# A three-layer transformer on 8 cores: long TensorE tasks of the attention loops are cut into pieces and laid at given steps

## The chip, the cores and the metric

The kernel runs as one program on the 8 NeuronCores of one Trainium2 chip. Four cores share a batch. Each core computes the attention of its whole batch in the first two layers and the results of its own quarter of the tokens in the third. The metric is device time of the slowest core in microseconds. Engines are named as in the profile: PE is TensorE (PEld its weight loads), DVE is VectorE, ACT is ScalarE, POOL is GpSimd and SP is SyncE, which here only issues DMAs.

## The reference

The reference first rotates the input, then applies three transformer layers, which the kernel numbers 0, 1 and 2. All that the change touches is the attention of each layer, here that of layer 1 (two batches of 1024 tokens, 288 channels, 16 heads of 18):

```python
xn = _ln(x, 1e-06) * (1 + sc_msa[:, None, :]) + sh_msa[:, None, :]
qkv = (xn @ w_qkv + b_qkv).reshape(B, N, 3, H, hd)
q, k, v = (qkv[:, :, 0], qkv[:, :, 1], qkv[:, :, 2])
q = _ln(q, 1e-05, qn_g, qn_b)          # layer 1 alone
k = _ln(k, 1e-05, kn_g, kn_b)          # layer 1 alone
attn = jax.nn.softmax(jnp.einsum('bqhd,bkhd->bhqk', q, k) * scale, axis=-1)
o = jnp.einsum('bhqk,bkhd->bqhd', attn, v).reshape(B, N, C)
```

Layers 0 and 2 are the same without the two norms of q and k. Behind each attention come a projection, a residual sum and a feed-forward network (with four experts in layer 0).

## The kernel before

**Units and parts.** A group of four heads, padded to 32 rows each, is a unit n (0 to 3). Queries are taken in halves of 512 columns, keys in two tiles of 512. A part g is one half of one unit, so layers 0 and 1 have eight parts: unit n is parts 2n and 2n + 1. Layer 2 has 256 queries, so four parts of half the width.

**The loop.** A part has 8 steps, one for each 128 keys. In step `at`, PE does the scores of step at + 1 (`scores`, L1275, two pairs of matmuls into the four banks `psS`), ACT takes their exponentials (`exps`, L969, two of 128x1024), and PE multiplies the probabilities of step `at` with the values (`weigh`, L1289, into `psO`). The program of PE is strictly in order. In a step it is: a pair of scores, a third of the step's tasks, a pair of scores, a third of the tasks, `weigh`, the last third.

**The tasks beside the loop.** They prepare what later parts need, and finish earlier parts. Each fills one PSUM bank and is emptied by one engine:

- `max`: one score tile of 128 queries by 512 keys, of which DVE takes the row maximum (L1249 on PE, L1109 on DVE). A part has 32 of them, done one part ahead; then comes `turn` (L1252, L1113), which turns the maxima into a row that four DMAs of SP put under the queries.
- `qk`: a tile of q or k of the next unit, 7 matmuls of 128x512 (L1174). ACT empties it with two activations, in layer 0 into the staged tile and `t32` (L1028, L1029), in layer 1 into `cen` and `sq` (L1012, L1013).
- `var`, `recip`, `spread` (layer 1 alone): head variances of all four tiles, 16 matmuls of 4 columns (L1229), copied by DVE (L1096). ACT takes the root, which needs a table load, and the next exponential needs another. DVE takes the reciprocal (L1099). `spread` (L1168, 16 matmuls for each tile) lays it over the rows, DVE multiplies (L1103), ACT adds the bias (L1028, L1029).
- `sums` and `outs`: row sums and normalisation of the part that has just ended (L1256 and L1115; L1168 and L1118).
- `v`: a tile of values.

**Banks.** Beside the loop there are three banks, `psM`, used in turn; in the opening, which runs before the first step, there are seven. PE waits before a task until the engine that empties the bank's last user is done. ACT does its tasks of step at after the exponentials of step at + 1, and `take` (L977), the copy of `psO` at a part's end, stands before them.

**Order.** The class `Plan` writes the order out by rules: `shift` has the maxima of each step, `beside` the other tasks, and `merge` spreads one among the other. Every engine walks through the same list. Units 1 to 3 are projected in the parts before them: in layer 0 the four `qk` of units 2 and 3 stand at steps 15, 17, 18 and 19, and in layer 1 at steps 11 to 14, with `var` and `recip` at 15 and two `spread` each at 17 and 18. Steps are counted from the start of the loop, and the numbers are those for unit 2; unit 3 has the same 16 steps later. Unit 1 is done in the opening and in the first steps.

Of the kernel before, what the change touches and what calls it, by code (L numbers as in the profile page):

```python
# [590 lines left out]
BY_ACT = ("xT", "qk", "v")  # L591


class Plan:
# [10 lines left out]
    def __init__(self, norm, queries):  # L605
# [4 lines left out]
        self.tiles = [("q", c, self.width) for c in range(self.halves)] + [("k", c, CH) for c in range(CPB)]  # L610
# [21 lines left out]
        beside = [[] for _ in range(self.parts * TPB)]
        for t, value in enumerate(values[ahead:]):
            beside[t].append(value)
        for n in range(1, 1 if self.few else QUADS):
            start = (n - 1) * self.halves * TPB
            for i, t in enumerate(p[n]):
                if norm and n == 1:
                    if i < cut + 2:
                        continue  # L640
                    at = start + (i - cut - 2) // 2
                elif norm:
                    at = start + (i - cut - 1 if i < cut else (-1, -1, 1, 1, 2, 2)[i - cut])
                elif n == 1:
                    if i < 2:
                        continue
                    at = start + 2 * (i - 2)
                else:
                    at = start - 1 if i < 1 else start + (TPB - lead) * i // len(p[n])
                (beside[at] if at >= 0 else opening).append(t)  # L650
# [1292 lines left out]
```

How the kernel before makes its waits and increments, by code:

```python
        @block.gpsimd  # L92
        def _(pool):
            pool.memset(ident[:, :], 0.0)
            pool.memset(sumrow[:, :], 0.0)
            pool.memset(eps[:, 0:1], LN_EPS)
            pool.memset(eps[:, 1:2], QK_EPS)
            pool.memset(blocks[:, :], 1.0 / HD).then_inc(made, 1)
            pool.wait_ge(made, 1)
            pool.affine_select(out=ident[:, :], in_=ident[:, :], compare_op=ALU.not_equal, fill=1.0,
                               base=0, pattern=[[-1, P]], channel_multiplier=1)
            pool.affine_select(out=sumrow[:, :], in_=sumrow[:, :], compare_op=ALU.not_equal, fill=1.0,
                               base=-SUMCOL, pattern=[[-HP, 4]], channel_multiplier=1)
            b = blocks[:, :].rearrange("p (a m) -> p a m", a=4)
            pool.affine_select(out=b, in_=b, compare_op=ALU.is_ge, fill=0.0,
                               base=0, pattern=[[-HP, 4], [0, HP]], channel_multiplier=1).then_inc(made, 1)
            pool.wait_ge(made, 2)
            pool.affine_select(out=b, in_=b, compare_op=ALU.is_ge, fill=0.0,
                               base=HD - 1, pattern=[[HP, 4], [0, HP]], channel_multiplier=-1).then_inc(made, 1)
            pool.wait_ge(made, 3)
            pool.affine_select(out=b, in_=b, compare_op=ALU.is_ge, fill=0.0,
                               base=HD - 1, pattern=[[0, 4], [-1, HP]], channel_multiplier=0).then_inc(made, 1)
            pool.wait_ge(made, 4)
```

## Time and profile before

| | |
|---|---|
| median of 3 runs | 1324.8 us (1313.07 to 1345.38) |
| the profiled execution, its own time | 1309.89 us |
| its span on the slowest core (core 1) | 1308.1 us |
| spans of the eight cores | 1299.4 to 1308.1 us |
| loop of layer 0, parts 0 to 7 | 189.15 to 405.75 us |
| loop of layer 1, parts 0 to 7 | 775.36 to 1021.15 us |
| loop of layer 2, parts 0 to 3 | 1203.2 to 1258.3 us |
| busy in the span | PE 87%, DVE 60%, ACT 49%, POOL 21% |

Times in rows are microseconds from the start of the span. A part of the loop is measured here from the start of its first exponential to that of the next part's. The exponential of a step starts soon after its scores, which PE does one step ahead, so the stretch between the first exponentials of steps k and k + 1 shows PE's step k - 1.

### The profile page before, as it was taken

Reading aid. Unit: us, or ns where it says so; the run is one execution under the profiler, and the core shown is the slowest. Engines: PE = TensorE matmul, PEld = TensorE weight load, DVE = VectorE, ACT = ScalarE, POOL = GpSimd, SP = SyncE. Lnnn points to the kernel's source line nnn. Section 1 sums busy time; section 2 is a strip of 40 time slices with the busy share of each in tenths; the row PEclk is TensorE's granted clock in tenths of the full one; section 3 lists DMA queues with packets and bytes.
Section 4 is the critical chain, followed back from the end, with each engine's and each line's share of the span. In section 5 each row is a group of like instructions: output and inputs, shape, how many; then the busy total and the mean of one; then the engine's idle time right before and its main releaser. Section 6 shows DMA issues by size and latency. Waiting matters only on the chain. (4 is left out here: it accounts for less than half of the span.)

```text
span 1308.1 us, 20448 instructions; the slowest of 8 cores (1299.4 to 1308.1 us)
## 1 busy us (share of the span) xinstructions
PE 1139.7 (87%) x7449; PEld 745.8 (57%) x7449; DVE 786.7 (60%) x1993; ACT 636.2 (49%) x1006; POOL 271.3 (21%) x345
## 2 busy tenths in 40 slices
PE   5996789899988699999997999999999559799975
PEld 3454653444335588898987764544533338775535
DVE  6887868776862625745437568566584172465823
ACT  3333436565665243333335436566666324364662
POOL 2000300001100366938001101010100050048023
PEclk9999899999998699999998879989799779999887
DMA  7631021210203042020000110102020401013210
GB/s 174 170 103 38 11 60 28 60 42 24 58 4 102 17 168 95 1 96 1 1 1 1 29 36 23 43 6 60 6 61 1 127 21 53 1 34 94 73 66 10
DMA packets 20936, 65.30 MB, mean 50 GB/s; under 512 B 6952, under 2 KB 11032, under 8 KB 18916
## 3 DMA queue, kind: packets, MB, share of 16 engines
q1 hardware_dynamic: 18208, 59.56, 16.3%
q0 software_dynamic: 2304, 3.54, 1.1%
q8 instruction: 60, 0.98, 0.3%
q10 hardware_dynamic: 324, 0.89, 0.3%
q14 instruction: 40, 0.33, 0.1%
HBM read 42.55 MB, written 0.33 MB: 33 GB/s over the span
## 5 line engine op out<-in xcount | busy, mean ns | idle before, releaser
L1109 DVE TENSOR_REDUCE n_stats<-a_psM 128x1 f32<-128x512 f32 x522 | 332.1, 684 | 105.4 <-PE a_psM L1249 86.1
L969 ACT ACTIVATE a_shared<-a_psS 128x1024 f32<-128x1024 f32 (+1 forms) x320 | 285.1, 938 | 163.3 <-PE a_psS L1275 162.6
L1249 PE MATMUL a_psM<-a_kh,a_qz 64*128 64x512 f32 x470 | 169.8, 481 | 19.1 <-DVE n_stats L1109 10.6
L1779 DVE TENSOR_TENSOR g_gl<-g_g,g_gh 128x512 fp32r<-128x512 f32 (+1 forms) x99 | 75.2, 762 | 181.5 <-ACT g_g L1747 181.2
L1289 PE MATMUL a_psO<-a_shared,a_v 128*32 128x512 f32 (+1 forms) x1280 | 164.8, 589 | 0.8 <-ACT a_shared L969 0.7
L1275 PE MATMUL a_psS<-a_qr,a_kr 55*128 55x512 f32 (+1 forms) x640 | 152.5, 421 | 11.4 <-DMA a_qr<-a_mh 5.3
L1249 PEld LDWEIGHTS a_psM<-a_kh,a_qz 64*128 64x128 f32 x470 | 69.6, 191 | 154.7 <-DVE n_stats L1109 122.6
L1275 PEld LDWEIGHTS a_psS<-a_qr,a_kr 55*128 55x128 f32 x640 | 84.1, 197 | 42.5 <-ACT a_shared L969 22.5
L1746 ACT ACTIVATE g_gh<-g_psU,f_b1e 128x512 fp32r<-128x512 f32 (+1 forms) x63 | 41.6, 660 | 104.4 <-PE g_psU L1808 104.4
L1823 PE MATMUL g_psA<-f_W2H,g_gh 128*128 128x288 f32 x234 | 70.1, 300 | 4.2 <-DVE g_gl L1779 3.9
L936 POOL MEMSET a_kr<- 128x2048 f32 x8 | 14.4, 1813 | 279.9 <-POOLq L79 147.7
L1823 PE MATMUL g_psA<-f_W2L,g_gh 128*128 128x288 f32 x234 | 69.5, 297 | 0.0
L1823 PE MATMUL g_psA<-f_W2H,g_gl 128*128 128x288 f32 x234 | 69.3, 296 | 0.0
L1476 POOL TENSOR_TENSOR f_W1L<-f_raw,f_W1H 128x288 fp32r<-128x288 f32 x24 | 21.0, 909 | 195.8 <-ACT f_W L1580 195.8
L1746 ACT ACTIVATE g_gh<-g_psU,g_b1e 128x512 fp32r<-128x512 f32 x36 | 24.8, 690 | 71.3 <-PE g_psU L1808 71.3
L1180 PE MATMUL a_psO<-ident 128*128 128x128 f32 x256 | 39.8, 313 | 20.1 <-PEq L79 20.1
L1556 PE MATMUL p_ps<-early_wp,room 128*128 128x288 f32 x144 | 44.0, 470 | 14.8 <-DVE early_wp L1464 11.4
L1808 PE MATMUL g_psU<-f_XH,f_W1H 128*128 128x512 f32 (+1 forms) x126 | 39.7, 398 | 15.1 <-ACTq L1736 15.1
L946 POOL TENSOR_TENSOR a_ql<-a_sq,a_qh 128x512 fp32r<-128x512 f32 x8 | 10.1, 1277 | 197.7 <-ACT a_sq L1029 197.7
L1109 DVE TENSOR_REDUCE n_stats<-a_psS 128x1 f32<-128x512 f32 x54 | 34.3, 682 | 27.9 <-PE a_psS L1243 13.9
L1289 PEld LDWEIGHTS a_psO<-a_shared,a_v 128*32 128x32 f32 x1280 | 26.0, 110 | 42.5 <-issue 31.0
L1180 PEld LDWEIGHTS a_psO<-ident 128*128 128x128 f32 x256 | 37.2, 226 | 21.9 <-issue 21.8
(326 smaller groups left out, 2338.7 us busy)
## 6 DMA issues: line engine op xcount, KB each, us to landing
r_wc<-in_w_cond SPq DMA_DIRECT2D x6, 1741.5 KB
f_raw<-in_w SPq DMA_DIRECT2D x5, 1728.0 KB, 7.8
f_raw<-in_w SPq DMA_DIRECT2D x6, 1296.0 KB, 10.9
room<-in_wqkv SPq DMA_DIRECT2D x3, 2304.0 KB, 9.6
a_qr<-a_qh SPq DMA_DIRECT2D x64, 72.0 KB
a_kr<-a_kh SPq DMA_DIRECT2D x56, 72.0 KB
a_qz<-a_qh SPq DMA_DIRECT2D x64, 36.0 KB
a_qr<-a_ql SPq DMA_DIRECT2D x32, 72.0 KB
```

Source lines behind the costliest of these rows:

```text
L969: act.activation(probs[kt % 2][:, 2 * pr:2 * pr + 2, :], psS[:, 2 * pr:2 * pr + 2, 0:QW], ACT.Exp, scale=SCALE).then_inc(ex, 1)
L1109: r = dve.tensor_reduce(mx[:, h * TPW + t, c:c + 1], ps, AX, ALU.max)
L1180: pe.matmul(psO[:, 0:P], k["ident"][:, :], k["ident"][:, :], start=True, stop=True)
L1249: r = pe.matmul(ps, qz[n % 2][rows, h % 2, t * P:(t + 1) * P], kh[unit % 2][rows, keys], start=True, stop=True)
L1275: r = pe.matmul(psS[:, h, 0:QW], kr[n % STACKS][rows, h // 2, kt * P:(kt + 1) * P], qr[n % STACKS][rows, h // 2, half * QW:(half + 1) * QW ...
L1289: r = pe.matmul(psO[HP * h:HP * (h + 1), 0:QW], v[:, kt, n * P + HP * h:n * P + HP * (h + 1)], probs[kt % 2][:, h, :], start=(kt == 0), st ...
L1476: r = pool.tensor_tensor(W1L[:, f, cols], ff.raw1[:, f, cols], W1H[:, f, cols].bitcast(F32), ALU.subtract)
L1556: r = pe.matmul(ps[:, n % 4, 0:C], o, wpg[:, q, :], start=(q == 0), stop=(q == QUADS - 1))
L1746: act.activation(gh[:, g % GS, :], psU[:, g % GS, 0:ch], func, bias=bias)
L1779: dve.tensor_tensor(gl[:, g % GS, :], g32[:, g % GS, :], gh[:, g % GS, :].bitcast(F32), ALU.subtract).then_inc(glow, 1)
L1808: r = pe.matmul(psU[:, g % GS, 0:ch], lhs, rhs, start=(a == 0), stop=(a == len(terms) - 1))
L1823: r = pe.matmul(psA[:, t, 0:C], lhs[:, h % GS, cols], rhs[e % 2][:, kt, :], start=(kt == 0 and a == 0), stop=(kt == KT - 1 and a == 2))
```

## The change

Tasks may be cut into pieces. `PIECES_OF` gives the number: a `qk` of 7 matmuls goes in 2, 2 and 3, a `var` (now one task for each tile, 4 matmuls) in 2 and 2, and `sums` and `outs` each in two halves. The function `place` puts each piece at a step. A bank is chosen when the first piece begins, as the one among those not held whose last user ended longest ago, and it is held until the last piece has ended. Only then are DVE and ACT told, and their lists have the task at the place of its last piece. The tiles of a unit go in the order q0, k0, k1, q1 where they went q0, q1, k0, k1, and the first half's maxima wait for the first three alone. Steps of the `qk` are now, with the same count, 15 and 16, 16 and 17, 19, 20 and 21 in layer 0 (units 2 and 3), and 7, 8, 11 and 12 in layer 1, the `var` at 13 to 16, `recip` at 16 and one `spread` at each of 17 to 20.

```diff
+PIECES_OF = {"qk": 3, "var": 2, "sums": 2, "outs": 2}
...
-        self.tiles = [("q", c, self.width) for c in range(self.halves)] + [("k", c, CH) for c in range(CPB)]
+        self.tiles = [("q", 0, self.width)] + [("k", c, CH) for c in range(CPB)] + [("q", c, self.width) for c in range(1, self.halves)]
...
+        def place(at, task, pieces=None):
+            pieces = PIECES_OF.get(task[0], 1) if pieces is None else pieces
+            for i, a in enumerate(at if isinstance(at, tuple) else (at,) * pieces):
+                beside[a].append((task, i, pieces))
...
+            s = (n - 1) * self.halves * TPB
+            if norm:
+                if n > 1:
+                    for j, at in enumerate(((s - 9, s - 9, s - 9), (s - 8, s - 8, s - 8), (s - 5, s - 5, s - 5), (s - 4, s - 4, s - 4))):
+                        place(at, p[n][j])
+                    for j in range(cut):
+                        place((s - 3 + j, s - 3 + j), p[n][cut + j])
+                    place(s, p[n][2 * cut])
+                for j, at in enumerate((0, 0, 1, 2) if n == 1 else (1, 2, 3, 4)):
+                    place(s + at, p[n][2 * cut + 1 + j])
+            elif n == 1:
+                place((s, s, s + 1), p[n][2])
+                place((s + 3, s + 3, s + 4), p[n][3])
+            else:
+                place((s - 1, s - 1, s), p[n][0])
+                place((s, s + 1, s + 1), p[n][1])
+                place((s + 3, s + 3, s + 3), p[n][2])
+                place((s + 4, s + 4, s + 5), p[n][3])
+        for g in range(self.parts):
+            place((g + 1) * TPB + 1, ("sums", g, 0))
+            place((g + 1) * TPB + 2, ("outs", g, 0))
...
+    def begin(self, task):
+        if task[0] not in ("recip", "xlow"):
+            age = lambda b: self.use[self.last_in[b]] if b in self.last_in else b - 99
+            bank = min((b for b in range(self.rooms) if b not in self.held), key=age)
+            self.held.add(bank)
+            self.bank[task], self.room_of[task] = bank, self.last_in.get(bank)
...
+        def last_of(half):
+
+            return NT - 1 if half else CPB
...
-                    for j in range(NT):
-                        for t in range(TPC):
-                            at = 4 * (TPC * j + t)
-                            r = pe.matmul(ps[:, at:at + 4], sq[:, j, t * P:(t + 1) * P], k["blocks"][:, 0:P:HP], start=True, stop=True)
+                    if piece == 0:
+                        after(pe, "qk", n, e)
+                    for t in share(TPC):
+                        r = pe.matmul(ps[:, 4 * t:4 * t + 4], sq[:, e, t * P:(t + 1) * P], k["blocks"][:, 0:P:HP], start=True, stop=True)
...
-                            wait_high(pe, unit, NT - 1)
+                            wait_high(pe, unit, last_of(half))
```

The order on PE around the variances of layer 1 before the change, steps 15 and 16, from the maximum ahead of the block (`a_psS<-a_qr,a_kr` are scores, `a_psM<-a_kh,a_qz` maxima, `a_psM<-blocks,a_sq` variances, `a_psO<-a_shared,a_v` is `weigh`):

```order
L1249 MATMUL a_psM<-a_kh,a_qz 128x512
L1229 MATMUL a_psM<-blocks,a_sq 128x4 x16
L1275 MATMUL a_psS<-a_qr,a_kr 128x512 x2
L1249 MATMUL a_psM<-a_kh,a_qz 128x512
L1289 MATMUL a_psO<-a_shared,a_v 32x512 x4
L1249 MATMUL a_psM<-a_kh,a_qz 128x512 x2
```

The same engine after the change, steps 14 and 15 of layer 1:

```order
L1291 MATMUL a_psM<-a_kh,a_qz 128x512
L1271 MATMUL a_psM<-blocks,a_sq 128x4 x2
L1320 MATMUL a_psS<-a_qr,a_kr 128x512 x2
L1291 MATMUL a_psM<-a_kh,a_qz 128x512
L1271 MATMUL a_psM<-blocks,a_sq 128x4 x2
L1334 MATMUL a_psO<-a_shared,a_v 32x512 x4
L1291 MATMUL a_psM<-a_kh,a_qz 128x512 x2
L1320 MATMUL a_psS<-a_qr,a_kr 128x512 x2
L1291 MATMUL a_psM<-a_kh,a_qz 128x512
L1271 MATMUL a_psM<-blocks,a_sq 128x4 x2
L1320 MATMUL a_psS<-a_qr,a_kr 128x512 x2
L1291 MATMUL a_psM<-a_kh,a_qz 128x512
```

The block of 16 matmuls has become eight pieces of 2 over four steps, each with a maximum on either side.

On PE again, a whole step with a `qk` in layer 1 after the change and the head of the next (steps 7 and 8, in which there were only scores, maxima and `weigh`):

```order
L1320 MATMUL a_psS<-a_qr,a_kr 128x512 x2
L1253 MATMUL a_psM<-a_XH,n_WH 128x512 x2
L1291 MATMUL a_psM<-a_kh,a_qz 128x512
L1320 MATMUL a_psS<-a_qr,a_kr 128x512 x2
L1253 MATMUL a_psM<-a_XL,n_WH 128x512 x2
L1291 MATMUL a_psM<-a_kh,a_qz 128x512
L1334 MATMUL a_psO<-a_shared,a_v 32x512 x4
L1253 MATMUL a_psM<-a_XH,a_WL 128x512 x2
L1253 MATMUL a_psM<-a_X,n_W 128x512
L1291 MATMUL a_psM<-a_kh,a_qz 128x512 x2
L1320 MATMUL a_psS<-a_qr,a_kr 128x512 x2
L1253 MATMUL a_psM<-a_XH,n_WH 128x512 x2
```

By the rule in `begin` the `qk` of the last row goes into the bank that the `qk` above it has just left, since its two neighbours have been used since.

On ACT, the end of part 1 of layer 0 and what follows, before the change (`a_u` is `take`, `a_qh` and `a_t` empty a `qk`):

```order
L969 ACTIVATE a_shared<-a_psS 128x1024 x16
L977 ACTIVATE a_u<-a_psO 128x512
L1028 ACTIVATE a_qh<-a_psM,a_bqk 128x512
L1029 ACTIVATE a_t<-a_psM,a_bqk 128x512
L969 ACTIVATE a_shared<-a_psS 128x1024 x4
```

And after it:

```order
L1012 ACTIVATE a_shared<-a_psS 128x1024 x16
L1020 ACTIVATE a_u<-a_psO 128x512
L1012 ACTIVATE a_shared<-a_psS 128x1024 x2
L1071 ACTIVATE a_qh<-a_psM,a_bqk 128x512
L1072 ACTIVATE a_t<-a_psM,a_bqk 128x512
```

The first `qk` of unit 2 is emptied one pair of exponentials behind `take`, and no longer straight behind it.

## Rows read from the trace of the kernel before

**Rows 1.** Spans and mean granted TensorE clock, core 1.

```profile
core 1: 1308.1 us, clock 0.928
```

**Rows 2.** The page: busy time of each engine, and the granted clock in 40 slices.

```profile
PE 1139.7 (87%) x7449; PEld 745.8 (57%) x7449; DVE 786.7 (60%) x1993; ACT 636.2 (49%) x1006; POOL 271.3 (21%) x345
...
PEclk9999899999998699999998879989799779999887
```

**Rows 3.** Exponentials (L969) by part: stretch, length, busy (x), granted clock, DMA, GB/s.

```profile
189.15:220.95 31.80, 15.85 (x16) 0.89 0.04 9
...
245.75:279.72 33.97, 15.73 (x16) 1.00 0.11 25
...
304.45:339.58 35.13, 15.74 (x16) 0.95 0.02 6
...
775.36:812.30 36.94, 15.91 (x16) 0.91 0.03 6
812.30:843.63 31.33, 15.68 (x16) 1.00 0.26 61
843.63:883.65 40.02, 17.12 (x17) 0.83 0.02 6
...
915.00:954.67 39.67, 17.12 (x17) 0.83 0.03 7
954.67:979.28 24.61, 15.51 (x16) 1.00 0.33 78
```

**Rows 4.** DVE in the loop of layer 0, groups by line and shape.

```profile
L1109 DVE TENSOR_REDUCE n_stats<-a_psM 128x1 f32<-128x512 f32 x221 | 140.0, 684 | 45.6 <-PE a_psM L1249 45.0
```

**Rows 5.** Timeline of PE in a plain step, part 5 of layer 0.

```profile
351.46 0.50 PE L1249 MATMUL a_psM<-a_kh,a_qz 64*128 64x512 f32 x2
...
353.17 1.06 PE L1289 MATMUL a_psO<-a_shared,a_v 128*32 128x512 f32 x8
354.16 0.50 PE L1249 MATMUL a_psM<-a_kh,a_qz 64*128 64x512 f32 x2
```

**Rows 6.** Timeline of PE and ACT, layer 0, step 15.

```profile
246.10 0.74 PE L1174 MATMUL a_psM<-a_XH,n_WH 128*128 128x512 f32 x2
246.68 0.62 PE L1174 MATMUL a_psM<-a_XL,n_WH 128*128 128x512 f32 x2
...
247.92 0.50 PE L1249 MATMUL a_psM<-a_kh,a_qz 64*128 64x512 f32 x1
...
251.28 0.50 PE L1249 MATMUL a_psM<-a_kh,a_qz 64*128 64x512 f32 x1 [1.45 <-ACT a_t L1029]
...
249.97 0.68 ACT L1028 ACTIVATE a_qh<-a_psM,a_bqk 128x512 fp32r<-128x512 f32 x1
```

**Rows 7.** Timeline of layer 1 from step 15 on: PE, then ACT, then DVE.

```profile
844.13 4.37 PE L1229 MATMUL a_psM<-blocks,a_sq 128*128 128x4 f32 x32 [0.31 <-DVE n_stats L1109]
...
849.58 1.93 PE L1289 MATMUL a_psO<-a_shared,a_v 128*32 128x512 f32 x8
...
855.03 0.79 PE L1249 MATMUL a_psM<-a_kh,a_qz 64*128 64x512 f32 x1 [1.51 <-DVE n_stats L1109]
...
852.20 1.28 ACT L1016 ACT_TABLE_LOAD   x1
...
848.54 0.23 DVE L1096 COPY a_var<-a_psM 128x64 f32<-128x64 f32 x1 [3.27 <-PE a_psM L1229]
...
853.87 0.55 DVE L1099 RECIPROCAL a_var<-a_sdev 128x64 f32<-128x64 f32 x1 [3.49 <-ACT a_sdev L1016]
...
860.76 0.75 DVE L1103 SCALAR_TENSOR_TENSOR a_sq<-a_psM,a_gb,a_cen 128x512 f32<-128x512 f32 x1 [1.03 <-PE a_psM L1168]
```

**Rows 8.** Busy times and granted clock (the number behind POOL's) in that stretch.

```profile
849.00:860.00 11.00, 9.49 (x55) 3.50 (x56) 4.87 (x8) 7.50 (x8) 0.00 (x0) 0.50 0.01 1
```

**Rows 9.** Timeline, plain part of layer 0: `sums` and `outs` on PE.

```profile
345.34 1.06 PE L1256 MATMUL a_psM<-sumrow,a_u 128*128 128x4 f32 x8
...
349.02 1.08 PE L1168 MATMUL a_psM<-ident,a_inv 128*32 128x128 f32 x32
```

More of the change, by code:

```diff
@@ L624, in __init__ @@
         if norm:
-            opening += [("bcen", 0, 0)] + p[0][0:cut:2] + p[0][1:cut:2] + p[0][cut:cut + 2] + values[0:1] + p[0][cut + 2:]
-            opening += self.merge(maxima, self.merge(p[1][:cut], values[1:5])) + values[5:6] + turn + p[1][cut:cut + 2]
+            own = 2 * cut
+            opening += [("bcen", 0, 0)] + p[0][:own] + values[0:1] + p[0][own:]
+            opening += self.merge(maxima, self.merge(p[1][:cut], values[1:5])) + values[5:6] + turn + p[1][cut:own + 1]
         elif self.few:
@@ L633, in __init__ @@
         for t, value in enumerate(values[ahead:]):
-            beside[t].append(value)
+            place(t, value)
         for n in range(1, 1 if self.few else QUADS):
[L636 to L650, printed above, removed]
@@ L675, in projection @@
         seq = [("qk", n, j) for j in tiles]
-        return seq + [("var", n, 0), ("recip", n, 0)] + [("spread", n, j) for j in tiles] if self.norm else seq
+        return seq + [("var", n, j) for j in tiles] + [("recip", n, 0)] + [("spread", n, j) for j in tiles] if self.norm else seq
     def maxima(self, g):
@@ L798, in staged, with bank @@
             return t[:, c * CH:c * CH + w]
-        def bank(use):
-            b = plan.banks[use][0]
+        def bank(task):
+            b = plan.bank[task]
             return psM[:, b, :] if b < RING else psS[:, b - RING, :]
@@ L1170, in spread_heads @@
                 return r
-            def split_product(ps, terms, last=True):
-                for a, (lhs, rhs) in enumerate(terms):
-                    r = pe.matmul(ps, lhs, rhs, start=(a == 0), stop=(last and a == len(terms) - 1))
-                return r
             def keep_clock(n):
@@ L1180, in keep_clock, with fill @@
                     pe.matmul(psO[:, 0:P], k["ident"][:, :], k["ident"][:, :], start=True, stop=True)
-            def fill(task):
-                kind, n, e, at, use = task
-                if use is None:
+            def fill(task, piece=0, pieces=1):
+                kind, n, e = task
+                if task not in plan.bank:
                     return
-                before = plan.banks[use][1]
-                if before is not None:
-                    after(pe, *plan.bank_user[before])
-                ps = bank(use)
+                if piece == 0 and plan.room_of[task] is not None:
+                    after(pe, *plan.room_of[task])
+                ps = bank(task)
+                share = lambda count: range(count * piece // pieces, count * (piece + 1) // pieces)
                 if kind == "xT":
@@ L1306, in _ @@
                         scores(at + 1, third)
-                    for task in step[cuts[third]:cuts[third + 1]]:
-                        fill(task)
-            for task in plan.closing:
-                fill(task)
+                    for task, piece, pieces in step[cuts[third]:cuts[third + 1]]:
+                        fill(task, piece, pieces)
+            for task, piece, pieces in plan.pe_closing:
+                fill(task, piece, pieces)
 class Prep:
```

133 lines of the change are left out of this document (78 added, 55 removed).

## The prediction

> **What bounds the kernel now.** I read the spans first: core 1 takes 1308.1 us at a mean granted clock of 0.928 [rows 1], and the profiled execution itself took 1309.9. The page then shows PE busy for 87% and no other engine above 60% [rows 2], but a busy PE is also one that waits inside its pipeline, so the loops have to be read part by part. The exponentials grouped by part do that [rows 3]: each row has 16 of them, 8 steps. (Where a row has 17, the extra one is a table load.)
>
> A part with nothing but scores, maxima and `weigh` lasts 24.61 us. Parts beside which a unit is projected last longer: in layer 0 parts 2 and 4 take 33.97 and 35.13, and part 0, with the rest of unit 1, 31.80. In layer 1 parts 1 and 3 take 31.3, parts 2 and 4 take 40.02 and 39.67, part 0 36.94. The excess over plain parts is what the change can touch. It is 9.3 + 10.5 + 7.1 = 27 us in layer 0 (against 24.7 there), and in layer 1 22.1 and 21.8 for units 2 and 3 and 12.3 for part 0, together 56. The two make 83 us, 6.3% of the run.
>
> What a plain step waits for: it lasts 354.16 - 351.46 = 2.70 us [rows 5], and four reductions of 684 ns are 2.74 [rows 4]. DVE sets it. PE has a little room: 1.0 us goes to `weigh` (353.17 to 354.16), and the other 1.7 hold eight matmuls of 0.50 us that overlap, with waits between. I estimate 2.2 us of work in all. A projection takes 247.92 - 246.10 = 1.82 us of PE [rows 6], so a step that has one is PE's, about 4 us, and DVE stands still meanwhile. The 221 reductions of layer 0 have 45.6 us of idle time ahead of them [rows 4], nearly all for maxima that came late. The two engines each wait for the other in turn, within one step.
>
> **Variances and root, layer 1, units 2 and 3.** This is the largest single item. The 16 matmuls of one block hold PE for 4.30 us, DVE waits 3.27 for them, then 3.49 for the root [rows 7]. Behind the block the granted clock is 0.50 for 11 us, that is 1.2 GHz [rows 8], and `weigh` takes 1.93 where it took 1.06 [rows 5, 7]. Ahead of the fall PE had been doing nothing but those matmuls of 4 columns. Parts 2 and 4 carry 15.4 and 15.1 of excess for this.
>
> After the change there are eight pieces of 4.30 / 8 = 0.54 us. With a junction of about 0.1 on each (the first two matmuls of a projection take 0.58, any two of the next five 0.50 [rows 6]), a step has 1.3 us more on PE, of which 0.4 fits into its room: 0.9 x 4 = 3.6. The root stays: ACT needs twice 1.28 for tables, and the root, between exponentials, DVE still stands before the reciprocal, and PE then finds no free bank. It stood 1.51 us there [rows 7], and I keep 1.3 with a full clock. Four `spread` of about 1.0 us on PE (as `outs`, of the same shape [rows 9]) and 0.75 on DVE [rows 7], now one a step, cost 0.9 to 1.0 each, 4.0 in all. That is 8.9 where 15.3 was: -6.4 for each unit. Bounds: if PE's work vanished behind DVE, only 4 x 0.75 + 0.55 + 4 x 0.2 = 4.4 would stay (-11); if the waits only moved, -2.
>
> By the Trainium skill ("TensorE: Matmul & The Clock Gate", section "HAM oscillation — how this bites in real kernels") the clock drops when PE has idle gaps. The row shows a fall with no gap, behind a block in which PE is recorded as busy throughout. By the rule alone the fall would not go with the block, the two units would keep about 4 us each of slow clock, and the sum below would be near -6 in place of -14.5.
>
> **Projections, layer 1, units 2 and 3.** Now they cost 31.3 - 24.6 = 6.7 us for four, in steps 11 to 14. In three pieces each has two more junctions, +0.15. The new cost is the bank. A piece-wise `qk` ends at the end of its step, and by `begin` the next task (the next `qk`, or the first maximum or variance of the step after) takes that same bank. PE is back at it after two maxima and a pair of scores, four matmuls that overlap, by my estimate 0.8 us. ACT can start when the last matmul's 0.4 to 0.5 us are over and needs 2 x 0.68 to empty it [rows 6], 1.8 us, so PE waits about 1 us, four times a unit (steps 8, 9, 12 and 13). Before, `weigh` lay in that time. Queued behind the waiting PE are the maxima, and DVE has two in hand, 1.37 us, so about half is hidden. I take 6.7 -> 8.7, +2 a unit. Bounds: -3 (pieces fit into PE's room, the wait is hidden) and +6 (all waits whole, DVE dry each time). Unit together: -4.4, two units -9.
>
> **Projections of layer 0, units 2 and 3.** At step 15 PE stands 1.45 us, to 251.28, for the bank of a `qk`, since ACT first does the exponentials, then waits for `weigh` to take `psO`, then empties it [rows 6]; the first `qk` now ends in step 16 and is emptied a step later, behind exponentials alone. That is 1.4 us saved, and some DVE time with it. In return a maximum of step 16 now meets that bank, about 1 us, and in step 17 `sums` and a `qk` hold two banks, so two maxima share one: a reduction of 0.68 and a matmul of 0.50 between them, some 0.5 us of waiting each. Steps 18 and 20 start with a bank still full, 1 us each. Against it stand the gaps that the pieces close. I get 8.5 to 9.5 where 9.3 and 10.5 were: -1 each, -2. Bounds -5 and +3 each.
>
> **Small items.** Part 0 of layer 0 (two projections in pieces, maxima of unit 1 free of the last tile): -1, bounds -4 and +3. Part 0 of layer 1: four `spread` over three steps and no longer over two; its slow clock (0.91 over the part [rows 3]) follows the variances of unit 1, which stay one block in the opening: -2, bounds -7 and +2. Openings: the first maximum waits for three tiles, not four, -0.5 in layer 0 and -1 in layer 1, where the variances of three tiles can also start sooner. SP's copies for the first half wait for the same tile as before, those of the second half for the last tile, 8 steps ahead of their use: nothing. `sums` and `outs`, 1.06 and 1.08 us on PE [rows 9], in two halves in 13 parts with maxima: half a block less in DVE's way, one bank less; +1, bounds -4 and +5. Layer 2 has only these two cut, in halves of 0.1 and 0.2: nothing.
>
> **Sum.** -9 - 2 - 1 - 2 - 1.5 + 1 = -14.5 us on 1309.9, so 1295. The three timed runs and the profiled one lie at 1310, 1313, 1325 and 1345, with a middle of 1319; the profiled execution is 9 below that. I give 1304. A measurement of this kernel can tell about 2%, 26 us, from no change.
>
> **Rivals.**
>
> - *The pieces really interleave* and a step costs no more than the dearer engine. For it: DVE's 45.6 us of idle time in layer 0 alone, and that PE's own waits and DVE's lie in the same steps. Units of layer 1 then go from 22 to about 12 (all PE work above DVE's pace, no bank waits), -20; those of layer 0 to about 5, -10; parts 0 -6, openings -1.5: -37, 1282. Against it: two banks left, and the hand-back above. Chance 0.27.
> - *Two banks are too few* (slower). 92 maxima (56 in layer 0, 36 in layer 1) are now issued while some piece-wise task holds a third bank. With two in hand PE can be one maximum ahead, so any 0.9 us of other work, `weigh` above all, leaves DVE dry. The bare cycle of one bank is 0.68 + 0.50 us [rows 4, 5] against 0.68 for a DVE that is fed. If each such maximum costs 0.68, that is +63, against the -37 of pure interleaving: +26, 1345. It decides from 0.4 us for each maximum (no gain left); at 0.68 it is 2% slower. Against it: the projections' steps leave DVE idle anyway. Chance 0.08.
> - *The clock falls in more places.* PE would stand for short times for banks in every projecting step. A slow stretch like that of rows 8 costs 4 to 5 us, by `weigh` at 1.93 for 1.06 us and the rest of PE's work in the same measure. If the stretches behind the variances stay (+9) and the units of layer 0 and the early steps of those of layer 1 get one each (+16), the run is at 1329. The rows speak against it: the part of layer 0 with the 1.45 us stand has clock 1.00 [rows 3, 6]. Chance 0.08. The Trainium skill has this as a rule of its own (same page, "A second HAM failure mode: psum-queue depth-cycling": PE idles briefly between groups as it cycles its banks, and the clock swings); the trace so far does not bear it out.
> - *The stall only moves.* ACT's root with its two table loads, not the block, sets the end at steps 16 to 18, and the gain of the variances is -2 a unit: sum -6, 1313. For it: the 3.49 us [rows 7]. Chance 0.10.
> - My forecast holds 0.47, from 1290 to 1318.
>
> **Range and chances.** 1278 to 1330 takes in the first, third and fourth rival and leaves out the second and the extremes of the first. Faster by over 2%: all of the first and a little of my own, 0.29. Slower by over 2%: 0.08. Within: 0.63.
>
> **What would show it.** Right: parts 2 and 4 of layer 1, with half the variances and the `spread`, at 31 to 33 us with clock 1.00; parts 1 and 3, with the projections and the other half, at 34 to 36; waits of PE for ACT's `cen` and `sq` of about 1 us at the heads of steps 8, 9, 12, 13; parts 2 and 4 of layer 0 at 33 to 34; plain parts at 24.7. Wrong: clock 0.50 inside parts 2 and 4 of layer 1, plain parts above 25.5 (then `sums` and `outs` cost), or parts with projections at 27 to 29 us (then the first rival). The forecast rests most on how long PE stands for a bank, which no row of before shows for two banks.

## The result and the profile after

The changed kernel is slower: 1358.3 us (median of 4 runs) beside 1335.1 for the kernel before on the same chip, a ratio of 1.027 with a 95% interval of 1.014 to 1.041. It is clear that it is slower, and open whether by more than 2%. The forecast was 1304, with 8 in 100 for slower by over 2%. The profiled execution took 1349.4 us. Some runs of either kernel were disturbed, with the cores of one die at a lower clock; ratios and rows use the others.

Span and mean granted clock of the slowest core, beside 1308.1 and 0.928 before [rows 1]:

```profile
core 1: 1347.7 us, clock 0.910
```

Of the page, the rows that answer to [rows 2]. PE has 41 us more busy time for the same 7449 instructions:

```profile
PE 1180.9 (88%) x7449; PEld 750.8 (56%) x7449; DVE 794.6 (59%) x2005; ACT 639.5 (47%) x1006; POOL 272.0 (20%) x345
...
PEclk9999989999997789999998979988698789998787
```

The exponentials (now L1012) by part, as in [rows 3]: stretch, length, busy (x), granted clock, DMA share, GB/s. The first five are parts 0 to 4 of layer 0, the next six parts 0 to 5 of layer 1.

```profile
187.58:220.83 33.25, 15.93 (x16) 0.90 0.02 6
220.83:247.15 26.32, 15.72 (x16) 0.94 0.32 76
247.15:286.06 38.91, 16.31 (x16) 0.96 0.07 24
286.06:311.37 25.31, 15.73 (x16) 1.00 0.30 74
311.37:350.29 38.92, 16.30 (x16) 0.96 0.02 6
789.72:828.18 38.46, 16.06 (x16) 0.84 0.04 9
828.18:866.90 38.72, 16.40 (x16) 1.00 0.20 47
866.90:903.96 37.06, 17.04 (x17) 0.86 0.03 7
903.96:946.94 42.98, 16.41 (x16) 0.86 0.19 45
946.94:988.77 41.83, 17.04 (x17) 0.74 0.02 6
988.77:1015.05 26.28, 15.73 (x16) 0.94 0.30 73
```

Every kind of part is dearer. Layer 0's projecting parts are at 38.9 where they had 34.0 and 35.1. Parts 1 and 3 of layer 1, which now hold `qk` from step 7 on and half the variances, went from 31.3 to 38.7 and 43.0. Parts 2 and 4, which were to fall to 31 to 33, are at 37.1 and 41.8, and the clock there is still low. A plain part has 25.3 or 26.3, not 24.7.

Two things stand behind this, and they have to be kept apart: what a step costs at full clock, and how long the clock is low. I therefore took all eight cores of each profile: the length of each loop, from its first exponential to its last one's end, and how much of it is at clock 0.50, as medians of the cores (a "loop" below is this). Before, layer 0 has 217.1 us with 13.7 slow and layer 1 has 244.6 with 32.0 slow. After, it is 232.3 with 22.2, and 268.5 with 62.8. Layer 2 went from 55.3 to 57.2; the openings and the rest of the program are 4 us shorter together. The cores of one execution lie some us apart (layer 1 after the change: 264.5 to 270.8).

DVE shows the cost from its side. It does the same reductions, but its idle time ahead of them grew, in layer 0 from 45.6 [rows 4] to

```profile
L1154 DVE TENSOR_REDUCE n_stats<-a_psM 128x1 f32<-128x512 f32 x221 | 141.2, 685 | 60.0 <-PE a_psM L1291 59.3
```

and in layer 1 from 40.4 us to 70.5. It is PE that comes late with maxima.

Pieces of the variances of unit 3 on PE, two matmuls each, in steps 14 to 16, with a `weigh` between the first two (steps counted as for unit 2):

```profile
942.87 1.01 PE L1271 MATMUL a_psM<-blocks,a_sq 128*128 128x4 f32 x4
943.81 1.94 PE L1334 MATMUL a_psO<-a_shared,a_v 128*32 128x512 f32 x8
...
947.25 1.01 PE L1271 MATMUL a_psM<-blocks,a_sq 128*128 128x4 f32 x4
...
949.35 1.01 PE L1271 MATMUL a_psM<-blocks,a_sq 128*128 128x4 f32 x4
...
953.31 1.01 PE L1271 MATMUL a_psM<-blocks,a_sq 128*128 128x4 f32 x4
```

And stretches of this unit with each engine's busy time: step 14 with the end of 13, then steps 15, 16 and 17. The granted clock is the third number from the end.

```profile
938.00:946.90 8.90, 8.90 (x38) 4.49 (x30) 3.74 (x7) 2.05 (x2) 0.00 (x0) 0.52 0.00 1
946.94:953.42 6.48, 6.48 (x25) 3.17 (x24) 2.75 (x6) 2.65 (x3) 0.00 (x0) 0.50 0.00 0
953.42:960.40 6.98, 6.98 (x26) 3.54 (x26) 3.60 (x8) 4.96 (x5) 0.00 (x0) 0.50 0.01 2
960.40:969.57 9.17, 9.17 (x74) 5.37 (x74) 4.27 (x8) 3.28 (x4) 0.00 (x0) 0.53 0.00 0
```

In the kernel before, on this core, the low clock began in the last third of the block of 16 matmuls and lasted 14 us. Here it begins beside the pieces and lasts 31 us, over four steps, with `weigh` at 1.94 us. It is the longer of the two units on this core (unit 2 has 10 us); six of the eight cores have one stretch of 31 us, in unit 2 or 3. As medians of the cores, slow clock went from 8.5 to 17.5 us in part 2, from 11.9 to 10.4 in part 4, and from 0 to 5.9 and 9.4 in parts 1 and 3. The block is gone, but the low clock is not; it has spread over more steps.

### The profile page after: what moved, and what is told of

The parts are those of the page before. It is cut to its first block and busy times, and to the rows that moved or that the text cites. A ratio compares the mean times of both kernels' runs of the same rounds, so it can differ in the third digit from the quotient of the medians.

```text
span 1347.7 us, 20475 instructions; the slowest of 8 cores (1337.2 to 1347.7 us)
## 1 busy us (share of the span) xinstructions
PE 1180.9 (88%) x7449; PEld 750.8 (56%) x7449; DVE 794.6 (59%) x2005; ACT 639.5 (47%) x1006; POOL 272.0 (20%) x345
## 5 line engine op out<-in xcount | busy, mean ns | idle before, releaser
L1012 ACT ACTIVATE a_shared<-a_psS 128x1024 f32<-128x1024 f32 (+1 forms) x320 | 289.3, 938 | 175.4 <-PE a_psS L1320 174.5
L1291 PE MATMUL a_psM<-a_kh,a_qz 64*128 64x512 f32 x469 | 174.0, 498 | 15.3 <-DVE n_stats L1154 9.7
L1334 PE MATMUL a_psO<-a_shared,a_v 128*32 128x512 f32 (+1 forms) x1280 | 175.5, 624 | 0.8 <-ACT a_shared L1012 0.7
L1320 PE MATMUL a_psS<-a_qr,a_kr 55*128 55x512 f32 (+1 forms) x640 | 164.6, 449 | 11.6 <-DMA a_qr<-a_mh 5.7
L1320 PEld LDWEIGHTS a_psS<-a_qr,a_kr 55*128 55x128 f32 x640 | 82.6, 206 | 46.5 <-ACT a_shared L1012 24.7
L1220 PE MATMUL a_psO<-ident 128*128 128x128 f32 x256 | 39.3, 310 | 20.4 <-PEq L79 20.4
L989 POOL TENSOR_TENSOR a_ql<-a_sq,a_qh 128x512 fp32r<-128x512 f32 x8 | 10.2, 1274 | 213.4 <-ACT a_sq L1072 213.4
L1154 DVE TENSOR_REDUCE n_stats<-a_psS 128x1 f32<-128x512 f32 x55 | 35.0, 683 | 25.4 <-PE a_psS L1285 13.8
```

The source lines that it names most:

```text
L1012: act.activation(probs[kt % 2][:, 2 * pr:2 * pr + 2, :], psS[:, 2 * pr:2 * pr + 2, 0:QW], ACT.Exp, scale=SCALE).then_inc(ex, 1)
L1154: r = dve.tensor_reduce(mx[:, h * TPW + t, c:c + 1], ps, AX, ALU.max)
L1220: pe.matmul(psO[:, 0:P], k["ident"][:, :], k["ident"][:, :], start=True, stop=True)
L1291: r = pe.matmul(ps, qz[n % 2][rows, h % 2, t * P:(t + 1) * P], kh[unit % 2][rows, keys], start=True, stop=True)
L1320: r = pe.matmul(psS[:, h, 0:QW], kr[n % STACKS][rows, h // 2, kt * P:(kt + 1) * P], qr[n % STACKS][rows, h // 2, half * QW:(half + 1) * QW ...
L1334: r = pe.matmul(psO[HP * h:HP * (h + 1), 0:QW], v[:, kt, n * P + HP * h:n * P + HP * (h + 1)], probs[kt % 2][:, h, :], start=(kt == 0), st ...
```

## The experiments

Each is given with its edit; "changed" is the changed kernel, "before" the one before. Unless said otherwise the median is of 4 runs and the ratio is to the runs of before on the same chip.

**Take the change apart.** e1 and e2 each leave one kind of cut out, e3 changes the choice of the bank, and e4 keeps only the variances' pieces (and tile order, one `spread` a step, bank rule).

```diff
-PIECES_OF = {"qk": 3, "var": 2, "sums": 2, "outs": 2}
+PIECES_OF = {"qk": 3, "var": 2}                # e1
+PIECES_OF = {"var": 2, "sums": 2, "outs": 2}   # e2, a qk in the step of its 2nd piece
+PIECES_OF = {"var": 2}                         # e4, qk at the steps of before
-            age = lambda b: self.use[self.last_in[b]] if ...
+            age = lambda b: self.use[self.last_in[b]] + (2.5 if self.last_in[b][0] == "qk" else 0) if ...   # e3
```

> The changed kernel with `sums` and `outs` whole again, all else as changed. Theory B (the clock: every step that feeds DVE late or holds PE with thin work lets the granted clock fall) and theory A (a held bank and a starved DVE) agree on the steps with `sums` and `outs`: 4.00 and 3.95 us at full clock in the changed kernel, 3.69 and 3.71 before. Whole again they should give 0.5 us a part back over 16 parts, 8 us; theory B adds the slow stretches of 3.4 us that lie in the plain steps (five in the changed run's core 1), each worth 1.3 to 1.6 us, so 14 us in all. If the cost were only the places of the projections (theory C), this is within 2 us of the changed kernel.

> The changed kernel with each `qk` whole again, in the step of its second piece (layer 1: steps 7, 8, 11, 12; layer 0: 16, 17, 19, 20). Theory A (a piece-wise `qk` holds one of three banks for a whole step and gives it to the next task while ACT still empties it): steps 7, 8 and 11, 12 of layer 1 fall from 5.45 and 5.73 to 4.5 and 4.1 us, 2.5 us a pair, 10 us in layer 1 and 4 in layer 0, 14 us less than the changed kernel. Theory C (a `qk` costs the same wherever it stands and however it is cut; the loss is that it stands in steps that were plain): these steps stay within 0.3 us, and the total within 3 us of the changed kernel.

> The changed kernel with one rule of the bank choice changed: a bank whose last user is a `qk` counts as used later, so the next task takes another bank and not the one ACT is still emptying. The hand-back theory, which is the prediction's own (PE waits about 1 us for ACT at the heads of steps 8, 9, 12, 13 of layer 1 and 18, 20 of layer 0): the waits go, 8 us less in all. The rival, that DVE is the one that is late in those steps since two banks are held in turn by maxima: the wait only passes to a bank that DVE is still reading, and the total stays within 3 us.

> Of the change only the variances in pieces (steps 13 to 16), one `spread` a step, the second query half last, and the bank rule; `qk` whole at the steps of the kernel before (11 to 14 in layer 1 made 3 steps earlier than the variances need: 11, 12, 13, 14), `sums` and `outs` whole. The prediction's term for the variances says -6 us for each of two units and 2 to 3 for the openings: 12 us less than the kernel before, so 1298 where it has 1310. Theory B says the fall of the clock stays wherever variances stand, as in the changed kernel (slow stretches of 10 to 31 us at each unit): 4 us less at most than the kernel before.

| run | median us | ratio, 95% | layer 0 / slow | layer 1 / slow |
|---|---|---|---|---|
| e1 | 1354.1 | 1.025 (1.017 to 1.034) | 228.1 / 18.8 | 272.5 / 79.7 |
| e2 | 1358.6 | 1.028 (1.017 to 1.038) | 232.7 / 39.3 | 266.6 / 68.6 |
| e3 | 1370.1 | 1.041 (1.030 to 1.052) | 239.0 / 40.4 | 273.0 / 74.6 |
| e4 | 1341.6 | 1.016 (1.003 to 1.030) | 220.3 / 20.5 | 268.2 / 75.6 |

e1: layers 0 and 2 gave back 4.2 and 1.9 us, and steps with `sums` and `outs` are at 3.69 and 3.71 us again. Layer 1 ate it with 17 us more of slow clock, for which no run has the reason. e2: steps 11 and 12 fell to 4.51 and 4.08 as theory A said, steps 7 and 8 hardly (6.32 and 4.15), and slow clock ate that too. Step 7 is the last of a part, where ACT has `take` to do: PE stands 1.45 us there for the bank of the whole `qk`. So the place has a price as well. e3: PE's wait for ACT at the head of step 8, in the changed kernel (first line), became one for DVE (second line, e3):

```profile
833.80 0.73 PE L1253 MATMUL a_psM<-a_XH,n_WH 128*128 128x512 f32 x2 [0.69 <-ACT a_sq L1056]
```

```profile
842.93 0.73 PE L1253 MATMUL a_psM<-a_XH,n_WH 128*128 128x512 f32 x2 [0.54 <-DVE n_stats L1154]
```

So the rival holds on the wait: with two banks it goes to whichever bank is next. The total did not stay within 3 us, as the rival had it, but rose (1370.1 us beside 1358.3). e4: with the other cuts put back, the variances' pieces make layer 1 24 us slower than before. It is as much as the whole change costs there, but not the same loss, for in e4 the pieces of steps 13 and 14 meet whole `qk`: these two steps take 9.8 and 10.7 us for unit 2, against 4.4 and 4.6 in the changed kernel, where the `qk` have left them. One sees why they disturb each other (step 14 of unit 2 on core 1, DVE and PE):

```profile
846.63 0.69 DVE L1152 TENSOR_REDUCE n_stats<-a_psM 128x1 f32<-128x512 f32 x1 [3.14 <-PE a_psM L1289]
...
849.30 0.50 PE L1289 MATMUL a_psM<-a_kh,a_qz 64*128 64x512 f32 x1 [1.73 <-ACT a_sq L1054]
```

A variance holds one bank, and the `qk` and the maxima share the other two: PE stands 1.73 us until ACT has emptied the `qk`, in step 13 and again in step 14.

**Is it the clock, and what brings it down?** Wider variance matmuls: the same weights, 128 columns of the same matrix in place of 4 of them, of which DVE reads every 32nd.

```diff
-  r = pe.matmul(ps[:, 4 * t:4 * t + 4], sq[...], k["blocks"][:, 0:P:HP], ...)
+  r = pe.matmul(ps[:, t * P:(t + 1) * P], sq[...], k["blocks"][:, :], ...)      # e5 on e4, e11 on changed
-  r = dve.tensor_copy(var[...], ps[:, 0:4 * TPC])
+  r = dve.tensor_copy(var[...], ps[:, 0:CH:HP])
   # e6, on before: 32 columns (blocks[:, 0:P:4], DVE reads every 8th), one block as it was
```

> The run with the variances in pieces alone (1341.6), with one thing changed: each variance matmul writes 128 columns, not 4 (the same weights, 128 columns of the same matrix, of which DVE reads every 32nd). If the clock fell because the pieces are thin work for PE, the slow stretches of steps 14 to 18 of layer 1 (11 us before each unit and 22 behind) shrink to those of the kernel before or vanish: 15 to 25 us less. If it fell because PE stands for a bank (1.73 us for ACT's `sq` at steps 13 and 14, since the held bank leaves two), wide matmuls change little there: within 4 us, or dearer by 0.1 us for each of 32 matmuls.

> The changed kernel itself with each variance matmul 128 columns wide, all pieces and places as changed. If thin work is what lets the clock fall there, the slow stretches of layer 1 fall from 63 us (median of the cores) to under 40 and the total by 10 to 17 us, to the 1335 of the run with wide pieces and whole `qk`, while the full-clock steps 7, 8, 11, 12 stay at 5.45 and 5.73 us. If PE's standing alone decides, within 4 us of the changed kernel.

> The kernel before with its block of 16 variance matmuls 32 columns wide in place of 4, all else the same. If thin work ahead of step 16 is what brings the clock down, parts 2 and 4 of layer 1 lose their slow stretch (8.5 and 12 us of clock 0.50) and fall from 39 and 40 us to 34 or 35: 8 us less than before in all. If the fall comes from the standing behind the block (1.51 us of PE at the root), it stays: within 3 us of before.

e5: 1335.3 us, ratio 1.013 (1.006 to 1.021); layer 1 254.5 with 34.1 slow, where e4 had 268.2 with 75.6. e11: 1342.9 us, ratio 1.020 (1.016 to 1.023); layer 1 258.2 with 30.7 slow, parts 2 and 4 at 34.8. So 10 us of the changed kernel's loss in layer 1 are low clock beside narrow variance matmuls, and steps 7, 8, 11, 12 stayed at 5.45 and 5.73 as expected. The count of cores says the same: in steps 13 to 16 of units 2 and 3 the clock is low on 4 to 8 of 8 cores in the changed kernel and on none in e11. In e5 the same steps still have it on 1 to 8, wide matmuls or not; in two of them, 13 and 14, PE stands for a bank (1.63 us in each on core 2). And its layer 1 is 9.9 us longer than before with only 2 us more of slow clock. e6 (10 runs) did nothing: 1.002 (0.998 to 1.007), layer 1 244.9 with 32.0 slow. In one block with 32 columns the fall stayed, on 8 of 8 cores; 128 columns in one block were not tried.

**The root and its place.** e8, on before, leaves the root out for units 2 and 3, whose q and k are then not the reference's; e9, on before, takes the reciprocal a step later and does one `spread` a step, at 17 to 20, where there were two each at 17 and 18.

```diff
-  act.activation(sdev[:, :], var[:, :], ACT.Sqrt, ...)
+  act.activation(sdev[:, :], var[:, :], ACT.Sqrt if n < 2 else ACT.Identity, ...)          # e8
-  ... (-1, -1, 1, 1, 2, 2)[i - cut]
+  ... (-1, 0, 1, 2, 3, 4)[i - cut]                                                        # e9
```

> The kernel before with the root of units 2 and 3 left out (ACT applies the identity in its place, so that the two table loads of 1.28 us go; what it computes for q and k of these units is then not the norm). If the root with its table loads is what holds the end of the variances (the rival that the stall only moves), steps 16 to 18 of layer 1 lose 2.5 to 4 us a unit, with the slow clock behind them up to 7 us a unit, 5 to 14 in all. If the block of variances alone sets it, nothing changes: within 3 us of before.

> The kernel before with the reciprocal of units 2 and 3 one step later (16, not 15) and one `spread` at each of steps 17 to 20, not two at 17 and 18; the block of variances stays whole at 15. It takes from the change only where the root is waited for. Leaving out the root altogether was worth 4.5 us of layer 1 (244.6 to 240.1). If DVE's 3.49 us for the root is what that was, the same comes back here with the root kept: 4 to 8 us less than before. If the wait only moves to PE at the first `spread`, within 3 us of before.

e8 (10 runs): 1317.6, ratio 0.997 (0.991 to 1.003), layer 1 239.2 on cores 4 to 7, where the same four had 244.3 before, -5.1. e9 (10 runs): 1314.9, ratio 0.998 (0.994 to 1.002), layer 1 241.4, -3.2. DVE's wait of 3.49 us ahead of the reciprocal [rows 7] is gone with the root kept (what of the 3.2 us is due to this and what to the `spread` was not taken apart):

```profile
851.53 0.54 DVE L1099 RECIPROCAL a_var<-a_sdev 128x64 f32<-128x64 f32 x1
```

The total cannot tell either from no change; the loop can. In the step of the variances the clock was low on all cores in both, so standing for the root is not what brings it down. It may draw the fall out: steps 16 and 17 of unit 2 are low on 7 of 8 cores before, and in e9 on 3 and 0.

**Nothing in pieces.** e10 keeps tile order, openings and `place`, but cuts nothing: `qk` at the steps of before, the four variances whole and 128 columns wide in step 15 with a maximum or more between two of them, the reciprocal at 16 and one `spread` at each of 17 to 20. e13 is e10 with 4 columns. e12 is e10 with layer 0's tile order of before; e15 is e12 with only layer 1's `qk` cut, in the same steps; e14 is e12 with variances in steps 15 and 16.

```diff
+PIECES_OF = {}                                            # e10, e12, e13, e14
+PIECES_OF = {"qk": 3}   # in layer 1 alone                # e15
-  place((s - 3 + j, s - 3 + j), p[n][cut + j])
+  place(s - 1, p[n][cut + j])                             # all six; e14: s - 1 + j // 2, recip s + 1, spread s + 2, 3, 4, 4
-  now.sort(key=lambda piece: (piece[0][0] not in ("sums", "outs"), ...))
+  now.sort(key=lambda piece: (norm and piece[0][0] not in ("sums", "outs"), ...))   # e16, on e12
```

> Nothing in pieces: second query half last and the openings of the changed kernel, `qk` whole at steps 11 to 14, the four variances as whole tasks with 128 columns a matmul all in step 15 with a maximum between two of them, reciprocal at 16, one `spread` at 17 to 20. The sum of what was measured: openings -4 (367.4 to 363.9 us with wide variances), root's wait -4 to -8 in all, parts 1 and 3 of layer 1 back to 31.3 from 39.6 us since no bank is held. That gives 8 to 14 us less than before. If the loss of the run with wide pieces lies in the tile order and not in the held bank, parts 1 and 3 stay above 35 and it is no faster than before.

> The run with whole tasks, with variance matmuls 4 columns wide in place of 128, and nothing else changed. If the width keeps the clock up, the slow stretch of step 16 of layer 1 comes back on all cores (0 of 8 cores with wide matmuls, 8 of 8 in the kernel before), and with it 3 to 5 us a unit and 3 us in the opening: 8 to 12 us more. If the later root and the maxima between the tasks were enough, the same time within 3 us.

> The run with whole tasks and wide variances, with layer 0's tile order as in the kernel before (q0, q1, k0, k1 for projections). If the order is what lets the clock fall at step 18 of layer 0, its loop goes from 221 back to 217 us and the total to 0.992 of before. If it is chance of the executions, layer 0 stays near 219 to 221 and the ratio at 0.995.

> The run with layer 0 as before, with the `qk` of layer 1 in three pieces in the same steps 11 to 14. The prediction priced the pieces of four `qk` at +2 us a unit; steps 11 and 12 of the changed kernel say 1.3 us for each `qk` at full clock (5.45 and 5.73 against 4.51 and 4.08), 5 a unit, 10 in all. If the cost came with the places and not with the cuts, layer 1 stays within 2 us of the whole version.

> The run with layer 0 as before, with two variances in step 15 and two in 16, reciprocal at 17, `spread` at 18, 19 and two at 20. Spread out, each variance should fit partly into PE's room of a plain step: step 15 from 8.94 to about 5.5 and step 16 from 1.82 to about 4, 1 us less a unit; with the clock falling over two steps as it does with pieces it is 5 us more.

> The run with layer 0 as before, with `qk` ahead of `sums` and `outs` within a step in layer 0, as in the kernel before. If that order is what brings the slow clock into step 17 (7.29 us with it, 5.88 in the kernel before), layer 0 goes from 221 to 217 us and the ratio from 0.995 to 0.992. If not, both stay.

| run | runs | median us | ratio, 95% | layer 0 / slow | layer 1 / slow |
|---|---|---|---|---|---|
| e10 | 10 | 1310.2 | 0.995 (0.992 to 0.998) | 221.2 / 23.9 | 239.6 / 20.5 |
| e13 | 11 | 1319.3 | 1.000 (0.997 to 1.004) | 221.3 / 25.6 | 245.0 / 37.6 |
| e12 | 11 | 1308.7 | 0.995 (0.992 to 0.998) | 221.3 / 25.6 | 239.4 / 20.5 |
| e15 | 10 | 1317.0 | 1.000 (0.998 to 1.003) | 220.6 / 23.9 | 249.0 / 20.5 |
| e14 | 10 | 1309.9 | 0.996 (0.993 to 0.999) | 222.0 / 27.3 | 239.5 / 20.5 |
| e16 | 7 | 1304.6 | 0.992 (0.988 to 0.996) | 216.6 / 10.2 | 242.9 / 29.0 |

e12 and e16 have the same order in layer 1 and differ there by 3.5 us, all of it short stretches of low clock that come and go between executions. So a few us of a loop are chance; I rest nothing on them without the steps at full clock or a count of cores behind it.

e10 gained about 6 us of the 8 to 14 expected. e14 gained nothing over e12: steps 15 and 16 of unit 2 take 5.12 and 6.13 us in place of 8.94 and 1.82, at full clock, and the loop is the same.

Width alone (e10 against e13). Steps 15 and 16 of layer 1 on core 0, first wide, then narrow; the tasks, their order and their places are the same:

```profile
844.13:853.07 8.94, 8.94 (x62) 5.47 (x62) 5.48 (x12) 5.56 (x6) 0.00 (x0) 1.00 0.00 1
853.07:854.89 1.82, 1.18 (x8) 0.50 (x6) 1.82 (x4) 1.82 (x2) 0.00 (x0) 1.00 0.00 0
```

```profile
842.58:853.90 11.32, 11.32 (x52) 7.55 (x52) 4.89 (x11) 5.56 (x6) 0.00 (x0) 0.62 0.00 0
853.90:856.42 2.52, 2.52 (x14) 0.69 (x13) 1.39 (x4) 1.94 (x2) 0.00 (x0) 0.69 0.01 3
```

With 4 columns the clock is low there on 8 of 8 cores, with 128 on none, and the two steps take 13.8 against 10.8 us. It is no chance of one execution: in e10, e12, e14, e15 and e16 no core has low clock in steps 15 and 16, of unit 2 or 3; in the kernel before, e6, e8, e9 and e13, with 4 or 32 columns, all eight have it in step 15. PE is recorded as busy for the whole of step 15 in both, so a gap between its matmuls is not what differs. In step 17 some cores fall with 128 columns too (6 of 8 in e10, unit 2). The stretch between the loops of layers 0 and 1, with the opening of layer 1, gains 2.5 us (364.8 against 367.3).

A cut `qk` alone (e12 against e15), steps 11 to 14: length, then busy PE, all at full clock; whole, then cut:

```profile
824.53:829.06 4.53, 4.46 (x25) 2.26 (x23) 2.59 (x5) 3.21 (x4) 0.00 (x0) 1.00 0.40 97
829.06:833.15 4.09, 4.02 (x23) 1.88 (x20) 1.88 (x4) 3.21 (x4) 0.00 (x0) 1.00 0.34 79
833.15:838.32 5.17, 4.83 (x25) 2.26 (x24) 3.34 (x7) 3.32 (x4) 0.00 (x0) 1.00 0.00 0
838.32:843.20 4.88, 4.68 (x24) 2.39 (x25) 2.87 (x6) 3.26 (x4) 0.00 (x0) 1.00 0.01 1
```

```profile
821.17:826.61 5.44, 4.93 (x23) 1.90 (x23) 3.15 (x6) 3.20 (x4) 0.00 (x0) 1.00 0.38 93
826.61:832.34 5.73, 5.04 (x23) 2.01 (x23) 2.65 (x5) 3.21 (x5) 0.00 (x0) 1.00 0.21 48
832.34:838.18 5.84, 5.15 (x24) 2.11 (x24) 3.26 (x7) 3.21 (x5) 0.00 (x0) 1.00 0.02 4
838.18:843.92 5.74, 5.06 (x23) 2.01 (x23) 2.66 (x5) 3.20 (x5) 0.00 (x0) 1.00 0.00 0
```

The four steps have 22.75 us against 18.67, with PE busy 20.18 against 17.99: 2.2 us more of busy time for the same matmuls, which I put down to the pipeline's junctions, and 1.9 us more of standing, 4.1 a unit.

One more run tells hold from cut. e7 is the changed kernel with each `qk` cut 6, 0 and 1 over the same steps, so the bank is held as long.

```diff
-                    for a in share(len(terms)):
+                    for a in (range(0, 6), range(0), range(6, 7))[piece] if pieces == 3 else share(len(terms)):
```

> The changed kernel with each `qk` holding its bank over the same steps and ending at the same place, but cut 6, 0 and 1 matmuls in place of 2, 2 and 3: nearly whole, with the hold left in. If the hold (two banks for the maxima meanwhile) is the cost of a `qk` in pieces, steps 7, 8, 11 and 12 of layer 1 stay at 5.4 to 5.7 us at full clock. If the interleaving itself is the cost (each cut a junction on PE), they fall to the 4.5 and 4.1 of the whole `qk`, 5 us a unit.

1350.4 us, ratio 1.027 (1.024 to 1.031). At full clock steps 11 and 12 took 4.84 and 5.11: above the whole `qk`'s 4.51 and 4.08 by 1.4 together, below the cut one's 5.45 and 5.73 by 1.2. Neither theory alone: about half is the hold with its late hand-back (and the one cut that e7 keeps), half the other cut.

Layer 0 (e12 against e16), step 17, core 1 with `sums` ahead of the `qk`, then core 2 with the `qk` ahead of `sums`, as before the change:

```profile
254.41:261.69 7.28, 6.97 (x32) 3.74 (x31) 2.78 (x6) 3.31 (x4) 0.86 (x1) 0.77 0.04 10
```

```profile
252.13:258.00 5.87, 5.50 (x32) 3.15 (x31) 2.82 (x6) 3.21 (x4) 0.74 (x1) 1.00 0.05 13
```

The tile order was not it (e12 stayed at 221.3), the order within the step was: 221.3 to 216.6. In the run shown and in e10, e12 and e13, all with `sums` ahead, the clock is low in this step on 7 or 8 of 8 cores for unit 2; in the kernel before and e16 on at most 3. For unit 3 it is less plain: 7 or 8 in e10, e12 and e13 and 2 in e16, but 3 in e15, with `sums` ahead, and 8 in the kernel before, there for 1 us at the head of the step. The lengths are plainer: layer 0 has 219.0 to 222.0 us in the seven profiles with `sums` ahead and nothing cut there (e4, e5, e10 and e12 to e15), and 216.6 to 217.2 in the five with `sums` behind. e16 beats both kernels: by 0.8% the one before, and by 3.4% the changed one (0.992 / 1.027, worked out from the two ratios).

## Why the prediction was wrong

**Variances (-6.4 a unit): the step that failed.** I took the slow clock of [rows 8] to belong to one unbroken block, and wrote it off once the matmuls stood two by two among others. The runs show that narrow matmuls bring the clock down scattered as well, and longer: 32.0 us of slow clock in layer 1 became 62.8. By e11 this is 10 us. The rest of the term was mis-sized as well. With the matmuls wide (e11) parts 2 and 4 take 34.8 us, 9.5 above a plain part of that run (25.3), and steps 13 and 14 take 2.1 us more than plain ones: 11.6 a unit, where the kernel before had 14.3 and 15.0 above its plain part. That is -2.7 and -3.4, near the bound that I had for waits that only move, and not -6.4. And where the pieces meet a `qk` (e4, e5) they cost more than the block did, even when wide.

My rival on the clock had the right event, and the wrong cause for the variances of the changed kernel: I tied it to PE's short stands for banks, and gave it 0.08 since a 1.45 us stand in layer 0 had left the clock alone [rows 3, 6]. Against that, [rows 7] had pointed elsewhere: nothing but 4-column matmuls ahead of the fall, with PE recorded as busy. But two things speak for the rival. With the stands of 1.6 to 1.7 us left in and only the width changed, e5 keeps 34 us of slow clock in layer 1 where e12, without held banks, has 20. And steps 9, 10, 25 and 26 have no variances at all: behind a `qk` cut over steps 7 and 8, or 23 and 24, the clock is low there on 4 and 7 of 8 cores in the changed kernel (7 and 4 in e1, 2 and 6 in e11), with the `qk` whole in the same places on 1 and 0 (e2), and in the kernel before on none. What in the held `qk` does this, the stands or the narrow `sums` behind them, is open.

The Trainium skill ("TensorE: Matmul & The Clock Gate", section "HAM oscillation — how this bites in real kernels") ties such falls to idle gaps of PE. In e10 and e13 PE is recorded as busy for the whole of step 15 by the rows above, and the clock is 1.00 in one and 0.62 in the other; here the measurement decides, and it is the width. Whether PE's array stands still within the record of a narrow matmul (0.26 us for 4 columns), no run shows.

**Projections (+2 a unit): mis-sized.** Measured +4.1 (e15). Junctions were priced at 0.15 us for each `qk`, 0.6 a unit, and are 2.2. The waits for ACT are there as foretold, 0.69 us and not 1 each; 1.9 us more of standing is near the 2 that I had left after hiding half. (The two terms make 2.6, of which I wrote 2.) e3 shows that another bank doesn't help here. In the changed kernel two of the four `qk` also moved to steps 7 and 8, which the forecast took for free; whole they cost 5.2 us above plain steps there (e2), and 3.2 in steps 11 and 12. The second rival (two banks too few) had this mechanism and a price far too high: the hold is about half of 4.1 us a unit (e7), not 0.68 us for each of the 18 maxima a unit that run beside a held bank.

**`sums` and `outs` (+1): mis-sized.** Steps went from 3.69 and 3.71 to 4.00 and 3.95 at full clock. That is 0.55 a part, some 9 us over 16 parts with a little in layer 2 (55.3 to 57.2), for which I had nothing. My own mark for that, plain parts above 25.5, was met by part 5 of layer 1 on this core (26.28, with some slow clock) and in layer 0 (25.6 in the median of the cores), and missed by a tenth in layer 1's median (25.4).

**Layer 0 (-3 with part 0): wrong sign.** It is +15. `sums` and `outs` are 4.2 of it (e1). Putting `sums` ahead of `qk` costs 4.7 when nothing is cut (e12, e16), an edit I did not price at all: it is one line of sorting in the diff. The rest, about 6, I put down to cut `qk`, but this is not shown: no run cut them in layer 0 alone, and e2, with them whole, left the loop at 232.7, with 17 us more of slow clock.

**What held, and what stays open.** The openings had the right sign, at twice the size (-1.5: -1.0 and -2.0). Part 0 of layer 1 (-2) gave 0.5. The root's wait: I kept 1.3 us for it; leaving it out gave 2.5 a unit. For layer 1, 10.3 of clock (e11), 8.2 of cut `qk` (2 x 4.1) and 4.4 of `sums` and `outs` (8 x 0.55) make 22.9, which looks like the 23.9 measured. But the variances gave back 6.1 at the same time (2.7 + 3.4), so some 7 us have no run of their own. Candidates are the slow clock of steps 25 and 26, which e11 still has (10.2 us in part 3), and the place of the `qk` in steps 7 and 8.

## What to carry to other kernels

Before cutting a long task up to interleave it, ask what it holds while it is open: a bank lent for a whole step, and an emptying that starts only at its end, cost more here (e5) than the block they replaced. Look for the cause of a low clock in what PE was doing ahead of it, and change the form of that work (wider matmuls, with the surplus columns thrown away) before its place; 128 columns did it here, 32 in one block did not. And price the order within a step as an edit of its own, also where the diff only sorts a list.

## What the hardware showed that I had not expected

A variance matmul with 128 columns costs hardly more than one with 4: the four of a tile take 1.16 us wide and 1.05 or 1.06 narrow, at full clock in step 15 of unit 2 in e12 (first line) and e13:

```profile
843.09 1.16 PE L1270 MATMUL a_psM<-blocks,a_sq 128*128 128x128 f32 x8
```

```profile
842.47 1.05 PE L1269 MATMUL a_psM<-blocks,a_sq 128*128 128x4 f32 x8
```

For that 0.1 us a tile, layer 1's loop had 17 us less of slow clock and was 5.4 us shorter (e13 against e10). The block 32 columns wide gained nothing; whether maxima between its tiles would have helped there was not tried.
